# A deeper ring of gathered rows, and two operands moved to PSUM, in a two-part graph network on one core

## The chip, the core and the metric

One core of a Trainium2 chip runs the whole program in one launch. The metric is the device time of one execution in microseconds; lower is better. PE is the matmul engine, DVE the vector engine, ACT the scalar engine, POOL the general engine that also issues indirect DMAs, SP the engine that issues plain DMAs. PSUM has eight banks, written by PE, that DVE and ACT read and write too.

## The reference

There are 12500 nodes with 256 features, and 200000 edges (`src`, `dst`) sorted by `dst`; all in float32. Cut to what is computed:

```python
h = relu(layernorm(x))
h = h @ W_pre + b_pre
for W, b in ((W1, b1), (W2, b2)):          # two graph convolutions, with self loops
    h = h @ W
    h = relu(segment_sum(h[src] * (dinv[src] * dinv[dst])[:, None], dst, n) + b)
x = x + h @ W_post + b_post
h = relu(layernorm(x)); xt = (h @ weight).reshape(n, 4, 64)
# attention over the first 12500 edges
alpha = softmax(leaky_relu(sum(xt[src] * attn_l, -1) + sum(xt[dst] * attn_r, -1), 0.01), axis=1)[:n]
out = x + repeat(einsum('nh,nhd->nd', alpha, xt[dst[:n]]), 4 heads)
```

`dinv` is one over the root of a node's degree, its self loop included.

## The kernel before

The nodes make 98 tiles of 128. The edges make 1563 chunks of 128; 16 chunks are an iteration (98 of them), 8 chunks a half (196 halves).

**Preparation.** Edge lists are read, turned by PE and kept as `idx` (source nodes) and `rel` (place of each destination in its tile). DVE checks that the sorted destinations fit the windows that the fast program takes (`flag_i`); a general program stands in the Else branches and isn't run here. Degrees are counted with matmuls (L771). Then 14 batches of 7 tiles are normalized, multiplied and scaled by `dinv` into `acc`, an array of all 98 tiles in SBUF, and stored as `tab1` in DRAM (`store_batch`). `acc` then already holds the self loops.

**A convolution** (run twice, c = 0 with `tab1`, c = 1 with `tab2`). POOL gathers 128 rows of 1 KB per chunk with one indirect DMA (L498) into `G`, a ring of 32 chunks in groups of 4; from the second round on it waits, per group, until PE has used what lay there (`g_agg`). DVE's `select` (L1063) compares 8 chunks of `rel` with node numbers `iota` and so makes 0/1 matrices `sel`, in a ring of 4 halves. PE multiplies `sel` with `G` (`chunk`, L829) and sums a half in one of four PSUM banks (`sums`), waiting for data per group of 4 chunks. DVE adds a sum to the two tiles that it can touch, each with a mask (`add_sums`, L1226); which two tiles is read from `tile_i` into registers. When a tile is complete, `rows` (L1146) scales it and adds the bias; PE turns it (`turn`), ACT applies relu (L592), PE multiplies (`project`), and ACT writes a row of the second table into `acc` (`table_row`, L597), which SP stores as `tab2` (L379). The second convolution's gathers wait for all of `tab2`. In the second convolution `residual` adds the input (`xin`, loaded by `load_x`, L389) plus `b_post` (L1155) and the product (L1157) into `acc` and takes the moments; ACT and PE then make `xtab` and `ltab`, which SP stores.

**The last stage** takes 14 batches of 7 tiles. SP reads seven window bases into registers (L439) and loads seven windows of `xtab` (L444); PE picks rows from them (L855), POOL gathers `ltab` rows (also L498), ACT takes exponentials (L623), and DVE's `attend` forms the attention output and adds it to `acc` into `ob` (L1205), which SP stores (L430). SP's loop, in order: wait until a window buffer is free, load the windows of batch b + 2, wait for `ob` of batch b, store it.

The iterations of a convolution are loops with registers on PE, DVE, ACT and SP, with four iterations ahead of the loop written out; POOL's program is written out whole. The order of work around a tile is fixed by hand: in iteration i, PE does `project` for tile i - 3 at chunk 6 and `turn` for tile i - 2 at chunk 12; ACT and DVE go by the same lags.

## Time and profile before

| | us |
|---|---|
| median of 3 runs | 4750.65 |
| lowest, highest | 4739.64, 4774.02 |
| profiled execution, own time | 4762.48 |
| span of the profile | 4760.4 |

The profile shows one execution. Busy time is that of an engine's instructions; a matmul's weight load (PEld) is counted apart. "Idle before" is the time that an engine stood before an instruction, and the arrow names what ended it; "issue" means that nothing that the profile shows was waited for.

| engine | busy us | share of the span |
|---|---|---|
| POOL | 3239.9 | 68% |
| PE | 3005.9 | 63% |
| DVE | 1556.0 | 33% |
| ACT | 442.4 | 9% |

### The profile page before, as it was taken

To read this page: it belongs to the slowest core of one execution; us is meant where nothing else is said; L and a number is where in the kernel's file an instruction comes from. 1 tells how busy PE (TensorE), PEld (TensorE's weight loads), DVE (VectorE), ACT (ScalarE), POOL (GpSimd) and SP (SyncE) were. 2 spreads that over 40 slices of the span, in tenths; PEclk is the share of its full clock that TensorE was granted. 3 is DMA by queue.
4 is the path that set the end of the run, shared out by engine and by line. 5 is a ranking of instruction groups with operands and counts; after the bars stand their busy time and mean duration, and the time that the engine had idled before them with its cause. 6 is when DMAs were issued, how large, how long until landed. Compare 5 with 4: busy or idle time off the path is not lost.

```text
span 4760.4 us, 41349 instructions
## 1 busy us (share of the span) xinstructions
PE 3005.9 (63%) x10533; PEld 2189.5 (46%) x10533; DVE 1556.0 (33%) x3675; ACT 442.4 (9%) x1165; POOL 3239.9 (68%) x3237
## 2 busy tenths in 40 slices
PE   6987565555565555555655666666666666666666
PEld 4755344444444444444444444444444444444444
DVE  6555222222222222222222333333333333333348
ACT  0036000000000000000000000000000000000022
POOL 1000777777777777777776777777777777777756
PEclk7569778888878888888887888878877888887875
DMA  1014333333333333333333444444444444444434
GB/s 46 0 63 131 103 106 108 107 108 107 106 108 107 107 107 109 107 107 107 108 106 96 112 113 115 110 115 115 113 112 112 115 115 116 115 114 114 115 91 136
DMA packets 262938, 499.81 MB, mean 105 GB/s; under 512 B 74743, under 2 KB 162857, under 8 KB 262889
## 3 DMA queue, kind: packets, MB, share of 16 engines
q0 software_dynamic: 153184, 410.14, 32.7%
q1 hardware_dynamic: 109706, 89.19, 6.1%
q14 instruction: 38, 0.31, 0.0%
q8 instruction: 10, 0.16, 0.0%
HBM read 447.30 MB, written 51.79 MB: 105 GB/s over the span
## 4 chain that ended last, share of the span: by engine, by line
POOL 56%; issue 19%; PE 14%; DMA 5%; DVE 3%; SPq 1%; ACT 1%; DVEq 0%; ACTq 0%; POOLq 0%
POOL G L498 56%; DMA G<-tab,idx 5%; PE agg L771 5%; PE agg L829 4%; PE pA L725 1%; PE pD L829 1%; PE pA L829 1%; DVE stats L1022 1%; PE pT L719 0%; PE pA L855 0%; DVE sel L1200 0%; ACT h L543 0%; SPq L439 0%; DVE sel L1197 0%; SPq L444 0%
## 5 line engine op out<-in xcount | busy, mean ns | idle before, releaser
L498 POOL DMA_INDIRECT G<-tab,idx x3126 | 3108.9, 995 | 1438.3 <-issue 1396.0
L829 PE MATMUL agg<-G,sel 128*128 128x256 f32 x3136 | 1089.7, 496 | 808.4 <-DMA G<-tab,idx 804.7
L829 PEld LDWEIGHTS agg<-G,sel 128*128 128x128 f32 x3136 | 736.1, 248 | 1097.3 <-DMA G<-tab,idx 737.9
L829 PE MATMUL pD<-G,sel 128*128 128x256 f32 x1568 | 580.0, 518 | 440.9 <-DMA G<-tab,idx 440.5
L829 PE MATMUL pA<-G,sel 128*128 128x256 f32 x1568 | 500.1, 468 | 334.5 <-DMA G<-tab,idx 332.4
L829 PEld LDWEIGHTS pD<-G,sel 128*128 128x128 f32 x1568 | 386.4, 261 | 596.1 <-issue 351.2
L1226 DVE SCALAR_TENSOR_TENSOR acc<-agg,here,acc 128x256 f32 x196 | 94.9, 484 | 1425.2 <-PE agg L829 1425.2
L829 PEld LDWEIGHTS pA<-G,sel 128*128 128x128 f32 x1568 | 346.0, 231 | 454.7 <-DMA G<-tab,idx 284.0
L1063 DVE TENSOR_TENSOR sel<-rel,iota 128x1024 f32<-128x1024 f32 x396 | 482.6, 1220 | 20.5 <-issue 16.6
L1226 DVE SCALAR_TENSOR_TENSOR acc<-pD,here,acc 128x256 f32 x98 | 47.4, 484 | 851.3 <-PE pD L829 851.3
L771 PE MATMUL agg<-sel,ones_b 128*1 128x80 bf16 x1568 | 224.9, 322 | 6.3 <-DVE sel L1078 6.3
L1226 DVE SCALAR_TENSOR_TENSOR acc<-pA,here,acc 128x256 f32 x98 | 47.4, 484 | 520.9 <-PE pA L829 520.9
L771 PEld LDWEIGHTS agg<-sel,ones_b 128*1 128x1 bf16 x1568 | 162.0, 103 | 69.2 <-DVEq L1084 6.7
L597 ACT ACTIVATE acc<-pA,dinv 128x256 f32 (+1 forms) x98 | 46.4, 473 | 1377.2 <-PE pA L725 1377.2
L498 POOL DMA_INDIRECT lg<-ltab,fst x98 | 117.2, 1196 | 61.0 <-issue 59.5
L592 ACT ACTIVATE xin<-pT 128x256 f32<-128x256 f32 x196 | 75.1, 383 | 696.9 <-PE pT L719 696.9
L725 PE MATMUL pX<-Wx,hT 128*128 128x264 f32 x392 | 137.4, 486 | 0.5 <-ACT hT L608 0.5
L719 PE MATMUL pT<-ident,h 128*128 128x128 f32 x392 | 104.6, 362 | 48.4 <-ACT h L543 47.9
L725 PE MATMUL pA<-W2s,xin 128*128 128x256 f32 x392 | 121.2, 440 | 1.1 <-ACT xin L592 1.1
L725 PE MATMUL pA<-Wp,xin 128*128 128x256 f32 x392 | 121.5, 440 | 0.3
L725 PE MATMUL pA<-Wc,hT 128*128 128x256 f32 x392 | 119.7, 433 | 2.9 <-ACT hT L565 2.9
L719 PEld LDWEIGHTS pT<-ident,h 128*128 128x128 f32 x392 | 65.3, 185 | 106.5 <-ACT h L543 79.6
(159 smaller groups left out, 2053.0 us busy)
## 6 DMA issues: line engine op xcount, KB each, us to landing
G<-tab,idx POOLq DMA_INDIRECT x3126, 2.8
xtab<-xin SPq DMA_DIRECT2D x98, 130.0 KB
tab<-acc SPq DMA_DIRECT2D x14, 896.0 KB, 4.1
tab<-acc SPq DMA_DIRECT2D x98, 128.0 KB, 2.6
xin<-in_x_dram SPq DMA_DIRECT2D x97, 128.0 KB
xin<-in_x_dram SPq DMA_DIRECT2D x13, 896.0 KB, 5.0
out_dram<-xin SPq DMA_DIRECT2D x13, 896.0 KB, 4.2
G<-xtab SPq DMA_DIRECT2D x98, 81.2 KB
```

The lines of the kernel that those rows point to most:

```text
L498: return pool.indirect_dma_start(out=to, out_offset=None, in_=table, in_offset=bass.IndirectOffsetOnAxis(ap=index, axis=0))
L592: act.activation(z[:, :, :].rearrange("p k n -> p (k n)"), pT[0][:, 0:D], ACT.Relu).then_inc(c_z, 1)
L597: act.activation(row(t), pA[0][:, 0:D], ACT.Copy, scale=dinv[:, bass.ds(t, 1)]).then_inc(c_out, 1)
L719: ins = pe.transpose(to[:, k * P:(k + 1) * P], of(k), ident[:, :])
L725: ins = pe.matmul(to[:, 0:n], lhsT(k), w[:, k, :], start=(k == 0), stop=(k == KH - 1))
L771: ins = pe.matmul(agg[q % 2][0:1, 0:DWIN], ones_b[:, 0:1], selb[:, q, :, j], start=(j == 0), stop=(j == CPH - 1))
L829: ins = pe.matmul(sums[s], sel[:, at, :], G[:, at, :], start=(j % CPH == 0), stop=(j % CPH == CPH - 1))
L1022: ins = dve.bn_stats(stats[:, m, k, :], of(m, k))
L1063: dve.tensor_tensor(to[:, s * CPH:(s + 1) * CPH, :], rel[:, bass.ds(i * CPI + q * CPH, CPH)].unsqueeze(2).to_broadcast([P, CPH, P]), iota[ ...
L1226: dve.scalar_tensor_tensor(out=row(at + a), in0=sums[s], scalar=mask[:, bass.ds(n, 1)], in1=row(at + a), op0=ALU.mult, op1=ALU.add).then_i ...
```

## The change

- **Ring.** `G` holds 96 chunks in 12 portions of 8; POOL and PE wait once per portion. `acc` shrinks from 98 tiles to a ring of 8 (`row(T)`). SP loads each tile's self loop into it from `tab1` or `tab2` (`load_self`), 8 tiles ahead.
- **What lay in `acc`.** The first table is staged in two buffers `tab` of 7 tiles, the second in `tsb`; the result of `residual` is stored to DRAM as `xres` (`store_res`). In the last stage `load_res` brings it back into `ob`, and `attend` adds in place. SP issues `load_res` of batch b + 2 after the store of batch b has landed.
- **PSUM.** One of the four banks for sums, `pA[1]`, now holds the node numbers (`iota_p`) and the bias row (`bias_p`). `select` and `rows` read them there. Three banks are left for sums.
- **Programs.** The convolutions of PE, DVE, ACT and SP are written out, so a half's two tiles are fixed when the program is built (`first_tile`) and `tile_i` goes; the preparation now checks that each half fits its fixed tiles.
- **`x`** is loaded four tiles ahead into four buffers.

The core of the diff (scratch buffers, semaphores and the general program are left out):

```diff
-CPG = 4
+CPG = 8
...
-HALF = 2
+HALF = 1
...
-SLOTS = 2 * GPI
-LAG = 2
+PORTIONS = 12
+SLOTS = PORTIONS * CPG
+AR = 8
+XR = 4
...
-    SUMS = 4
...
+    SUMS = 3
...
+    xres = nc.dram_tensor("xres", (NP, D), F32).ap()
...
-        acc = sb("acc", [P, TILES, D])
-        accf = acc[:, :, :].rearrange("p t d -> p (t d)")
+        acc = sb("acc", [P, AR, D])
...
-        G = sb("G", [P, RING * CPH, D])
+        G = sb("G", [P, SLOTS, D])
...
-        sums = [bank[:, 0:D] for bank in (agg[0], agg[1], pD, pA[1])]
+        sums = [bank[:, 0:D] for bank in (agg[0], agg[1], pD)]
+        iota_p = pA[1][:, 0:P]
+        bias_p = pA[1][:, P:P + D]
...
-                             acc[:, bass.ds(n * FB, FB), :]).then_inc(p_w[b], 16)
+                             tab[:, b, :, :]).then_inc(p_w[b], 16)
...
             def store_tab2(t):
                 sp.wait_ge(c_out, t + 2)
-                sp.dma_start(tab2[cols(t), :], acc[:, bass.ds(t, 1), :].rearrange("p a d -> p (a d)"))\
-                  .then_inc(c1_w, 16)
+                sp.dma_start(tab2[cols(t), :], tsb[:, t % 2 if isinstance(t, int) else 0, :])\
+                  .then_inc(c1_w[t % 2 if isinstance(t, int) else 0], 16)
...
+            def store_res(t):
+                sp.wait_ge(c_out, t + (TILES + 2))
+                sp.dma_start(xres[cols(t), :], row(t + TILES)).then_inc(c2_r, 16)
+
...
+
+            def load_self(c, t):
+                T = t + c * TILES
+                s = T % AR if isinstance(T, int) else 0
+                sp.dma_start(row(T), (tab2 if c else tab1)[cols(t), :]).then_inc(a_in[s], 16)
+
+            for b in range(2):
...
+                for t in range(AR):
+                    load_self(0, t)
+                for t in range(TILES + 2):
+                    if t + AR < TILES:
+                        sp.wait_ge(c_tmp, t + 1)
+                        load_self(0, t + AR)
+                    if t >= 2:
+                        store_tab2(t - 2)
+                for t in range(XR):
+                    load_x(t, P)
+                for t in range(AR):
+                    if t == 0:
+                        for s in range(2):
+                            sp.wait_ge(c1_w[s], 16 * (TILES // 2 + 1))
+                    sp.wait_ge(c_tmp, t + TILES - AR + 1)
+                    load_self(1, t)
+                for t in range(TILES + 1):
+                    if t < TILES:
+                        store_res(t)
+                        if t + XR < TILES:
+                            load_x(t + XR, LAST if t + XR == TILES - 1 else P)
+                    if t >= 1:
+                        store_x(t - 1)
+                    if t + AR < TILES:
+                        sp.wait_ge(c2_r, 16 * (t + 2))
+                        sp.wait_ge(c2_h, t + 1)
+                        load_self(1, t + AR)
...
+            def load_res(b, q):
+                sp.dma_start(ob[:, q, :, :], xres[bass.ds(b * (FB * P), FB * P), :].rearrange("(t p) d -> p t d", p=P))\
+                  .then_inc(f_res[q], 16)
...
                         load_windows(b + 2, q)
                         sp.wait_ge(f_ob, b + 1)
                         store_out(b, q, FB)
+                        sp.wait_ge(f_out[q], j * 16 + 16)
+                        load_res(b + 2, q)
...
+                    for n in range(HALVES):
+                        H = n + c * HALVES
+                        s = H % PORTIONS
+                        if H >= PORTIONS:
+                            pool.wait_ge(g_agg, H - PORTIONS + 1)
+                        for j in range(min(CPG, C - n * CPG)):
+                            gather(G[:, s * CPG + j, :], table, idx[:, n * CPG + j:n * CPG + j + 1]).then_inc(g_in[s], 16)
...
+                        if n % FB == 0 and not first:
+                            act.wait_ge(p_w[n // FB], 16 * i)
+                        act.activation(tab[:, n // FB, n % FB, :], tsb[:, n % 2, :], ACT.Copy,
                                        scale=dinv[:, bass.ds(i * (2 * FB) + n, 1)]).then_inc(p_tab, 1)
...
+                if isinstance(t, int):
+                    act.wait_ge(c1_w[t % 2], 16 * (t // 2 + 1))
+                else:
+                    act.wait_ge(c1_w[0], t * 16 + 16)
                 act.wait_ge(c_a, t + 2)
-                act.activation(row(t), pA[0][:, 0:D], ACT.Copy, scale=dinv[:, bass.ds(t, 1)]).then_inc(c_out, 1)
+                act.activation(tsb[:, t % 2 if isinstance(t, int) else 0, :], pA[0][:, 0:D], ACT.Copy, scale=dinv[:, bass.ds(t, 1)]).then_inc(c_out, 1)
...
+            def chunk(c, n, j):
+
+                H = n + c * HALVES
+                if j == 0:
+                    pe.wait_ge(g_sel, H + 1)
+                    pe.wait_ge(g_in[H % PORTIONS], landed(H))
+                    if H >= SUMS:
+                        pe.wait_ge(g_add, 2 * (H - SUMS + 1))
+                ins = pe.matmul(sums[H % SUMS], sel[:, H % RING * CPH + j, :], G[:, H % PORTIONS * CPG + j, :],
+                                start=(j == 0), stop=(j == CPH - 1))
+                if j == CPH - 1:
                     ins.then_inc(g_agg, 1)
 
...
+                    for i in range(ITERS + 4):
...
-            dve.wait_ge(s_gate, 1)
-            link(dve.tensor_tensor(gchk[:, 0, :], base_bc[:, :], gchk[:, 1, :], ALU.is_lt))
-            link(dve.tensor_reduce(fsum[:, 1:2], gchk[:, 0, 0:ceil(E, CPG * P)], axis=AX.X, op=ALU.add))
+            dve.wait_ge(s_iota, 3)
+            link(dve.tensor_scalar(tstart, tstart, 0.0, float((TILES - 2) * P), ALU.max, ALU.min))
+            link(dve.tensor_tensor(first_h, hbase, tstart, ALU.subtract))
+            used = ceil(C, CPH)
+            link(dve.scalar_tensor_tensor(out=over[:, 0:HALVES], in0=first_h, scalar=float(2 * P - WIN), in1=first_h,
+                                          op0=ALU.subtract, op1=ALU.mult))
+            link(dve.tensor_reduce(fsum[:, 3:4], over[:, 0:used], axis=AX.X, op=ALU.max))
+            link(dve.tensor_scalar(fsum[:, 1:2], fsum[:, 3:4], 0.0, None, ALU.is_gt))
...
-            def select(to, i, s, q, last):
-
-                dve.tensor_tensor(to[:, s * CPH:(s + 1) * CPH, :],
-                                  rel[:, bass.ds(i * CPI + q * CPH, CPH)].unsqueeze(2).to_broadcast([P, CPH, P]),
-                                  iota[:, :].unsqueeze(1).to_broadcast([P, CPH, P]),
-                                  ALU.is_equal).then_inc(last, 1)
-
...
+            def select(H):
+
+                s, n = H % RING, H % HALVES
+                dve.tensor_tensor(sel[:, s * CPH:(s + 1) * CPH, :],
+                                  rel[:, n * CPH:(n + 1) * CPH].unsqueeze(2).to_broadcast([P, CPH, P]),
+                                  iota_p.unsqueeze(1).to_broadcast([P, CPH, P]), ALU.is_equal).then_inc(g_sel, 1)
...
-                dve.scalar_tensor_tensor(out=tmp[:, b, :], in0=row(t), scalar=dinv[:, bass.ds(t, 1)],
-                                         in1=(b2_bc if c else b1_bc)[:, :], op0=ALU.mult, op1=ALU.add)\
+                dve.scalar_tensor_tensor(out=tmp[:, b, :], in0=row(T), scalar=dinv[:, bass.ds(t, 1)],
+                                         in1=bias_p, op0=ALU.mult, op1=ALU.add)\
...
-                    if not first:
-                        dve.wait_ge(f_out[q], 16 * j)
+                    dve.wait_ge(f_res[q], j * 16 + 16)
                     for k in range(KH):
...
+                        o = ob[:, q, :, k * P:(k + 1) * P].rearrange("p f (r d) -> p f r d", d=DH)
+                        ins = dve.tensor_tensor(o, o, att[:, :, :].unsqueeze(2).to_broadcast([P, FB, P // DH, DH]),
+                                                ALU.add)
                     ins.then_inc(f_ob, 1)
...
+                dve.wait_ge(p_t, TILES)
+                link(dve.tensor_copy(iota_p, iota[:, :]))
+                for H in range(RING):
+                    select(H)
...
+                        dve.wait_ge(c_tmp, TILES)
+                    link(dve.tensor_copy(bias_p, (b2_bc if c else b1_bc)[:, :]))
+                    loaded = 0
+                    for n in range(HALVES):
+                        H = n + c * HALVES
+                        at = first_tile(n)
+                        dve.wait_ge(g_agg, H + 1)
+                        if H:
+                            dve.wait_ge(g_add, 2 * H)
                         for a, mask in enumerate((here, beyond)):
...
+                            T = at + a + c * TILES
+                            if at + a >= loaded:
+                                dve.wait_ge(a_in[T % AR], 16 * (T // AR + 1))
+                                loaded += 1
+                            dve.scalar_tensor_tensor(out=row(T), in0=sums[H % SUMS][:, :], scalar=mask[:, n:n + 1],
+                                                     in1=row(T), op0=ALU.mult, op1=ALU.add).then_inc(g_add, 1)
+                        if H + RING < 2 * HALVES:
+                            select(H + RING)
+                        if n % 2 == 0:
+                            if due(n // 2 - 1) and n // 2 < TILES - 1:
+                                dve.wait_ge(g_add, 2 * H + 2)
+                                rows(c, n // 2 - 1, (n // 2 - 1) % 2, 1)
+                            if c and due(n // 2 - 3):
+                                if n // 2 == 3:
+                                    for s in range(2):
+                                        dve.wait_ge(c1_w[s], 16 * (TILES // 2 + 1))
+                                residual(n // 2 - 3)
+                    dve.wait_ge(g_add, 2 * (c + 1) * HALVES)
+                    for t in (TILES - 2, TILES - 1):
+                        rows(c, t, t % 2, 1)
+                    if c:
+                        for t in range(TILES - 3, TILES):
+                            residual(t)
```

## Rows read from the trace of the kernel before

**Rows 1.** The page, part 4: the chain that ended last, by engine.

```profile
POOL 56%; issue 19%; PE 14%; DMA 5%; DVE 3%; SPq 1%; ACT 1%; DVEq 0%; ACTq 0%; POOLq 0%
```

**Rows 2.** Windows: us, busy time (count) by engine, PEclk, DMA share, GB/s.

```profile
286.00:486.00 200.00, 144.61 (x589) 97.48 (x589) 110.72 (x473) 126.10 (x308) 0.08 (x1) 0.88 0.37 120
486.00:2517.00 2031.00, 1200.72 (x3687) 869.99 (x3688) 437.22 (x678) 80.91 (x189) 1555.11 (x1563) 0.81 0.37 107
...
2532.00:4562.00 2030.00, 1287.46 (x4243) 952.56 (x4244) 688.89 (x1808) 168.64 (x470) 1553.70 (x1563) 0.81 0.45 113
...
4593.00:4760.00 167.00, 103.17 (x280) 75.96 (x280) 128.37 (x166) 53.08 (x162) 117.21 (x98) 0.53 0.47 127
```

**Rows 3.** Groups by line: busy us, mean ns | idle before, releasers.

```profile
L498 POOL DMA_INDIRECT G<-tab,idx x3126 | 3108.9, 995 | 1438.3 <-issue 1396.0 <-PE agg L829 17.4 <-DMA tab<-acc 15.2
...
L1063 DVE TENSOR_TENSOR sel<-rel,iota 128x1024 f32<-128x1024 f32 x396 | 482.6, 1220 | 20.5 <-issue 16.6 <-DMA tab<-acc 3.9
...
L1146 DVE SCALAR_TENSOR_TENSOR xin<-acc,dinv,b_bc 128x256 f32<-128x256 f32 x196 | 96.0, 490 | 48.1 <-DVE acc L1226 47.8
...
L1155 DVE TENSOR_TENSOR tsb<-xin,bp_bc 128x256 f32<-128x256 f32 x98 | 40.7, 416 | 0.3 <-DMA xin<-in_x_dram 0.3
```

**Rows 4.** Timeline of POOL, its first gather.

```profile
485.92 1.10 POOL L498 DMA_INDIRECT G<-tab,idx  x1 [471.46 <-issue]
```

**Rows 5.** Line 498 alone: duration min/median/max; a releaser (us, times).

```profile
L498 POOL DMA_INDIRECT G<-tab,idx x3126: 942/946/1997, 485.9 to 4560.7; - x196
...
  PE agg L829: 17.4, 57
```

**Rows 6.** Timeline, first convolution: start us, us, what [idle before <-releaser].

```profile
999.52 0.48 DVE L1226 SCALAR_TENSOR_TENSOR acc<-agg,here,acc 128x256 f32 x1 [8.32 <-PE agg L829]
999.83 0.95 POOL L498 DMA_INDIRECT G<-tab,idx  x1 [0.30 <-issue]
...
1000.31 1.22 DVE L1063 TENSOR_TENSOR sel<-rel,iota 128x1024 f32<-128x1024 f32 x1
1001.08 1.27 POOL L498 DMA_INDIRECT G<-tab,idx  x1 [0.30 <-issue]
```

**Rows 7.** Timeline of all engines, last stage.

```profile
4643.79 3.19 DVE L1200 TENSOR_REDUCE sel<-sel 128x448 f32<-128x1792 f32 x1
...
4644.88 0.94 POOL L498 DMA_INDIRECT lg<-ltab,fst  x1 [0.30 <-issue]
```

**Rows 8.** The page, part 6: DMA issues, KB each, us to landing.

```profile
tab<-acc SPq DMA_DIRECT2D x14, 896.0 KB, 4.1
tab<-acc SPq DMA_DIRECT2D x98, 128.0 KB, 2.6
...
xin<-in_x_dram SPq DMA_DIRECT2D x13, 896.0 KB, 5.0
```

**Rows 9.** Timeline of DVE in the preparation.

```profile
39.25 0.56 DVE L968 TENSOR_REDUCE G<-G 128x1 f32<-128x391 f32 x1
...
41.24 0.27 DVE L977 TENSOR_SCALAR acc<-acc 128x196 f32<-128x196 f32 x1
```

**Rows 10.** Chain that ended last, in the last stage: start us, us, what.

```profile
4638.48 1.10 DVE xin L1205
4639.79 0.41 SPq L430
4640.53 3.40 SPq L439
4644.15 0.32 SPq L444
...
4647.15 1.87 DMA G<-xtab
...
4659.90 1.10 DVE xin L1205
```

**Rows 11.** Line 430, the store of the output: time to landing.

```profile
DMA to landing us min/median/max: 4.2/4.2/4.5
```

More of the change, by code:

```diff
@@ new lines, in build_gnn @@
+        raw_s, raw_d = part(0, RW).bitcast(I32), part(RW, RW).bitcast(I32)
+        rawf_s, rawf_d = part(2 * RW, RW), part(3 * RW, RW)
+        dstT = part(4 * RW, RW)
+        chk = part(0, 2 * CHUNKS).rearrange("p (a c) -> p a c", a=2)
+        prod = part(2 * RW, KH * 2 * D).rearrange("p (k a d) -> p k a d", k=KH, a=2)
+        over = part(0, CHUNKS)
+        drs = part(0, 3 * TILES).rearrange("p (a t) -> p a t", a=3)
+        degr = Gf[0:TILES, 3 * TILES:3 * TILES + P]
+        assert 2 * CHUNKS <= 2 * RW and KH * 3 * D <= 2 * RW and 3 * TILES + P <= RW
@@ L277, in hold, with landed, row, first_tile @@
             eng.sem_inc(s_passed[name], 1)
-        LEFT = FULL + (REST > 0) - (ITERS - 2) * CPI
-        def gathered(c, u, s):
-            last = (ITERS // 2 - 1) * CPG + min(max(LEFT - s * CPG, 0), CPG)
-            if isinstance(u, int) and u == ITERS // 2 - 1:
-                return 16 * (c + 1) * last
-            return u * (16 * CPG) + (c * last + CPG) * 16
-        LEAD = 4
+        C = FULL + (REST > 0)
+        def landed(H):
+            return 16 * sum(min(CPG, C - n % HALVES * CPG) for n in range(H % PORTIONS, H + 1, PORTIONS))
         def cols(t):
             return bass.ds(t * P, P)
-        def row(t):
-            return acc[:, bass.ds(t, 1), :].rearrange("p a d -> p (a d)")
-        def staged(c, s):
-            return c * (ITERS // 2 + (s < 2)) + 1
-        def iterations(eng, body, peel=False):
-            for i in range(LEAD):
-                body(i, i % 2, i // 2)
-            with eng.Fori(LEAD // 2, ITERS // 2 - peel) as u:
-                for r in range(2):
-                    body(u * 2 + r, r, u)
-            if peel:
-                for r in range(2):
-                    body(ITERS - 2 + r, r, ITERS // 2 - 1)
-        def due(i, lag):
-            return not isinstance(i, int) or 0 <= i - lag < TILES
+        def row(T):
+            return acc[:, T % AR if isinstance(T, int) else 0, :]
+        def first_tile(n):
+            return min(max(n // 2 - (n % 2 == 0), 0), TILES - 2)
+        def due(t):
+            return 0 <= t < TILES
         @block.sync
@@ L531, in _ @@
                     if c:
-                        pool.wait_ge(c1_w, 16 * TILES)
-                    with pool.Fori(0, FULL + (REST > 0)) as k:
-                        hold(pool, "pool", w_idx, k + (c * (FULL + (REST > 0)) + 1))
-                        gather(G[:, 0, :], table, stage[:, 0:1]).then_inc(w_in, 16)
+                        pool.wait_ge(c1_w[0], 16 * (TILES + 1))
+                    with pool.Fori(0, TILES) as t:
+                        with pool.Fori(0, C) as k:
+                            hold(pool, "pool", w_idx, t * C + k + (c * TILES * C + 1))
+                            gather(G[:, 0, :], table, stage[:, 0:1]).then_inc(w_in, 16)
                 attention_rows(False)
@@ L551, in _, with sequence @@
             act.activation(drs[:, 1, :], drs[:, 0, :], ACT.Sqrt).then_inc(s_droot, 1)
-            def sequence(i, last):
+            def sequence(i, first, last):
                 done = i * (2 * FB)
@@ L582, in _ @@
             act.sem_inc(c_out, 1)
+            for s in range(2):
+                act.sem_inc(c1_w[s], 16)
+            act.sem_inc(c2_r, 16)
             act.sem_inc(c2_w, 32)
```

359 lines of the change are left out of this document (136 added, 223 removed).

## The prediction

> **What bounds the kernel now.** I read the chain of work that ended last first: over half of it is POOL and a further fifth is issue time [rows 1], so one engine sets the pace and the question is what it does. The table by stage comes next [rows 2]: each convolution takes 2030 us and holds 1563 gathers, in which POOL is busy 1555 us while PE works 1201 or 1287 us and DVE 437 or 689 us. Both convolutions together are 4061 of the 4760 us. The row of the gathers names what POOL idles for [rows 3]: of 1438 us, 471 passed before the first gather [rows 4] and 15.2 until the last store of `tab2` had landed; the rest is 0.30 us a gather, and the 57 gaps put down to `agg`'s matmuls, 17.4 us together, are no longer than the others [rows 5]. So the ring of 32 chunks never holds POOL back. A gather costs its own time plus a gap of 0.30 us [rows 6], whatever the others do.
>
> What can be won is in the spread of one gather: shortest 942, median 946, longest 1997 ns, and a mean of 995 ns [rows 3, 5]. The timeline shows where the long ones stand [rows 6]. The gather at 999.83 runs beside an add of a sum (PSUM and one SBUF operand) and takes 0.95 us. The one at 1001.08 begins while `select` (two SBUF operands, 1000.31 to 1001.53) still runs and takes 1.27 us. The lost time in each convolution is the busy time less 1563 x 0.946 = 1478.6 us: 76.5 and 75.1 us, **152 us** in all [rows 2, 5]. DVE instructions that read two full rows from SBUF inside the convolutions are `select` (396 of 1.22 us), the scaling in `rows` (196 of 0.49 us, right before or after a `select`) and the first add of `residual` (98 of 0.42 us, second convolution only) [rows 3]. The two convolutions lose the same, so the residual add takes next to nothing today.
>
> **The change, part by part.** *Selection and bias from PSUM.* `select` and `rows` keep their count and size, but their second operand comes from PSUM, so each reads one SBUF operand, as the adds of the sums do that leave a gather at 0.95 us. That removes the 152 us from POOL, the engine on the path, so all of it shortens the span. DVE may run these a little slower or faster from PSUM; with 437 to 689 us busy of 2030 it covers that. The bounds are zero (the select stalls a gather by something other than its second operand) and 152 us (every gather at the median). I take 152, because the adds have the new instructions' shape and are nearest. That it is the write that stalls is spoken against by the reduction of 3.19 us with a single SBUF operand, beside which a gather still takes 0.94 us [rows 7], and by the adds, which write full rows too.
>
> *The residual add that stays.* It still reads two SBUF operands, and its place moves: it now follows two adds, a `select` and a `rows`, behind matmuls that start once a whole portion has landed. A DVE instruction set off by landings keeps a fixed phase to the gathers, so a harmless phase may become a harmful one. Ends: 0 and 98 x 0.42 = 41 us [rows 3]. By chance it covers a gather's start one time in three (0.42 of 1.25 us) and costs half its length: 98 x 0.33 x 0.21 = 7 us. I take **+8**, with the small operations of the normalization.
>
> *Ring of 96 chunks, waits per 8 instead of 4.* Nothing on POOL: it waits for no slot today. PE starts a portion up to 4 gathers later; the slack of 740 us or more per convolution [rows 2] hides it, and the last portion holds 3 chunks before and after, so the end of a convolution is the same.
>
> *Accumulator of 8 tiles.* 196 loads of 128 KB on SP's queue, each issued when a tile's `rows` is done, 7 tiles (some 140 us) ahead of need; a 128 KB transfer lands in about 2.6 us [rows 8]. POOL's gathers take the same time in the second convolution, where the DMA share is already 0.45 against 0.37 [rows 2], so the added traffic costs zero; uncovered, one load would cost 3 us per convolution. Queued behind the new waits on SP are the stores of `tab2` and `x`, which have 20 us per tile. The first table goes through two buffers of 7 tiles: ACT waits for a store of 4.1 us [rows 8] that has one batch, 200/14 = 14 us [rows 2], to land: zero.
>
> *Between the convolutions* POOL stands 15.2 us until the last row of `tab2` has landed [rows 3]. The order of steps there is unchanged, but four loads of `x` are now issued behind the last store where one was: between -1 and +4, I take **+1**.
>
> *Preparation.* DVE drops the compare and reduction of 392 (about 0.56 us each) and six short operations on 196 (about 0.27 us each), and adds five like these, all on the path to the first gather [rows 9]: 5 x 0.3 - 2 x 0.56 - 6 x 0.27 = -1.2, with the gaps **-1.5**; bounds -3 and +2.
>
> *Written-out programs.* POOL's is written out already and shows 0.30 us gaps throughout, so I take zero for the others, which are not on the path; the other end is a rival.
>
> *The last stage pays.* `acc` no longer holds the rows, so each batch is loaded back from `xres` into `ob`. In SP's loop `load_res` first waits until the store from the same buffer has landed, and behind that wait on SP stand the window loads of the next batch. These are on the path now: in the chain [rows 10] the output add at 4638.48 leads to the store at 4639.79, to the reading of seven bases at 4640.53 (3.40 us), to seven issues from 4644.15 and the landing at 4649.02, to PE and ACT, and to the next add but one at 4659.90: 21.42 us for two batches. The store takes 4.2 us to land [rows 11]. The reading of bases now starts when it has landed and `load_res` is issued, at 4639.79 + 4.2 + 0.74 (what a store's issue takes on SP, 4640.53 - 4639.79) against 4640.53 today: 4.2 us more per hop. Windows 3, 5, 7, 9, 11 and 13 wait for stores 0, 2, 4, 6, 8 and 10: 6 hops, **+25**. The load itself (5.0 us for 896 KB [rows 8]) has over 15 us until its add: zero. Bounds: 3 hops' worth (+13) if the other chain's slack takes part, and 6 x 6.3 = +38 if store and load of 896 KB delay each other.
>
> **The sum.** 4762.5 - 152 + 8 + 1 - 1.5 + 25 = 4643.5 us against the profiled execution, whose own time is 11.8 us over the median of the runs (4750.65). Taking that off gives **4632 us**, 2.5% faster.
>
> **The rivals.** *(A) The residual add falls into the gathers' start.* Speaking for it: fixed phases; against: a third of the phases are harmful. Most of the 41 us, say 40: 4664 us.
>
> *(B) The selects still stall POOL, and SP's wait in the last stage alone decides.* Place: SP's loop over batches; price: +25. It decides once less than 25 + 8 of the 152 us is won back, a fifth. For it: no row shows a 128 x 1024 instruction with an SBUF first operand and a PSUM second; against: [rows 6, 7]. With nothing won: 4750.65 + 25 + 1 - 1.5 = 4775 us, slower than before. The skill's sentence on the early probe leads here.
>
> *(C) The written-out programs of PE and DVE must be fetched, and PE becomes the bound.* PE works 1201 or 1287 of 2030 us per convolution, so pauses matter from 740 us, 7.6 us in each of 98 tiles. With 10 us per tile the convolutions would take 1201 + 980 = 2181 and 2267 us, 4751 + 151 + 237 + 25 = 5164 us. Against it: POOL's 3126 gathers in a row, with a mean gap of (1438 - 471 - 15)/3125 = 0.30 us [rows 3, 4]. The Trainium skill, "Advanced Engine Details and Errata", section "ISA Cache", gives 32 KB per engine (128 KB on TensorE) in lines of 256 instructions, which such programs leave; no row here shows a pause from it.
>
> *(D) The change doesn't do what it says*: a program that took its general branch would take many times as long; worked out from the inputs, the first node of each half iteration lies within 18 of its even share, and the fixed pairs of tiles allow 48, so I give this no share.
>
> **How the numbers follow.** Forecast 0.80, A 0.10, B 0.07, C 0.03. The forecast's own span: relief 152, residual 0 to 41, last stage 13 to 38, the rest -4 to +6, and a scatter of the runs shown of -11 to +23 us. The ends do not all fall together; 4600 to 4675 takes in A and leaves out B, C and some of the forecast's edges. A measurement of this kernel can tell about 1% from no change. Faster by over 1% (below 4703): forecast and A, 0.90; within 1%: B, 0.07; slower: C, 0.03.
>
> **What the new profile would show.** Gathers: mean near 948 ns, the longest ones beside the residual add; convolutions of about 1954 and 1962 us; POOL's idle still issue. The last stage about 192 us instead of 167, with SP waiting for the output store. The seam still about 15 us. Wrong would be: gathers of 1.2 us and more beside selects (B), PE with long issue gaps and POOL waiting for it (C), a convolution two shorter by less than convolution one (A), or a last stage whose period stays 21.4 us.

## The result, and the profile after

| | before | after |
|---|---|---|
| median us | 4751.12 (8 runs) | 4636.67 (8 runs) |
| lowest, highest | 4739.64, 4774.02 | 4630.6, 4638.36 |
| profiled execution: span | 4760.4 | 4635.4 |

The ratio is **0.9752**, with a 95% interval of 0.9734 to 0.977: 2.5% faster, 4.7 us from the forecast of 4632. The span fell by 125.0 us. The windows of the new trace (same columns as [rows 2]: us, then busy time of PE, PEld, DVE, ACT, POOL, then PEclk, DMA share, GB/s) show where; they are the two convolutions and the last stage from its first gather of `ltab`.

```profile
483.70:2437.50 1953.80, 1123.90 (x3675) 876.71 (x3676) 426.22 (x678) 80.89 (x189) 1477.92 (x1563) 0.80 0.41 118
2456.50:4413.70 1957.20, 1161.22 (x4230) 919.42 (x4231) 662.68 (x1804) 162.07 (x469) 1481.39 (x1563) 0.79 0.51 131
4449.00:4635.40 186.40, 103.30 (x280) 76.50 (x280) 128.65 (x166) 53.55 (x162) 119.53 (x98) 0.54 0.66 183
```

Against [rows 2], POOL's busy time in the convolutions fell from 1555.11 and 1553.70 to 1477.92 and 1481.39 us, and the convolutions shortened by nearly the same; the last stage grew from 167.0 to 186.4. Cut at the gathers themselves, the account is:

| stretch | before | after | difference | forecast |
|---|---|---|---|---|
| to the first gather | 485.9 | 483.7 | -2.2 | -1.5 |
| convolution 1 | 2031.0 | 1953.8 | -77.2 | -152 + 8 for both |
| between them | 15.19 | 19.01 | +3.8 | +1 |
| convolution 2 | 2029.5 | 1957.2 | -72.3 | |
| last gather to first pick of the last stage | 36.6 | 40.9 | +4.2 | 0 |
| first pick to the end | 162.1 | 180.8 | +18.7 | +25 |
| sum | | | -125.0 | -119.5 |

The lines that answer to [rows 3]: first POOL's gathers and DVE's `select` in the table of groups, then, in the answers on one line, the shortest, median and longest ns of `rows` and of the first add of `residual`.

```profile
L529 POOL DMA_INDIRECT G<-tab,idx x3126 | 2959.4, 947 | 1439.5 <-issue 1436.4
...
L1082 DVE TENSOR_TENSOR sel<-rel,pA 128x1024 f32<-128x1024 f32 x392 | 474.2, 1210 | 0.0
```

```profile
L1164 DVE SCALAR_TENSOR_TENSOR xin<-acc,dinv,pA x196: 472/475/482, 523.5 to 4426.1; 128x256 f32<-128x256 f32 x196
```

```profile
L1174 DVE TENSOR_TENSOR tsb<-xin,bp_bc x98: 415/418/472, 2537.9 to 4435.7; 128x256 f32<-128x256 f32 x98
```

The mean gather fell from 995 to 947 ns. POOL's idle time is the same (1438.3 before, 1439.5 now), and all but 3.1 us of it is issue. `select` takes 1210 ns from PSUM against 1220 from SBUF, `rows` 475 against 490: the new operands cost DVE nothing. The answer on line 529 alone, against [rows 5], has a longest gather of 1221 instead of 1997 ns; the 1.8 us put down to PE are six gaps of the usual 0.30 us, not waits of the ring.

```profile
L529 POOL DMA_INDIRECT G<-tab,idx x3126: 942/946/1221, 483.7 to 4412.8; - x196
...
  PE agg L861: 1.8, 6
```

The first gather, which [rows 4] had at 485.92:

```profile
483.73 1.10 POOL L529 DMA_INDIRECT G<-tab,idx  x1 [468.80 <-issue]
```

The chain by engine, which in [rows 1] was POOL for more than half:

```profile
PE 53%; issue 25%; DVE 19%; DMA 1%; ACT 1%; SPq 1%; POOL 0%; DVEq 0%; ACTq 0%; POOLq 0%
```

This line misleads if it is read alone. PE now waits once for a whole portion, and the profile books that wait as issue: PE's work on a portion begins 2.9 us (median) after the start of the portion's last gather, and a gather takes a median of 2.8 us to land. PE and DVE are busy only 1124 and 426 of 1954 us, while POOL goes from gather to gap to gather without a break. The windows and the gathers' row, not the chain, say who sets the pace.

### The profile page after: what moved, and what is told of

It reads as the page before. It is cut to its first block, busy times and chain, and to the rows that moved or that the text cites. A ratio compares the mean times of both kernels' runs of the same rounds, so it can differ in the third digit from the quotient of the medians.

```text
span 4635.4 us, 34712 instructions
## 1 busy us (share of the span) xinstructions
PE 2814.5 (61%) x10533; PEld 2174.0 (47%) x10533; DVE 1517.5 (33%) x3670; ACT 436.7 (9%) x1165; POOL 3093.2 (67%) x3237
## 4 chain that ended last, share of the span: by engine, by line
PE 53%; issue 25%; DVE 19%; DMA 1%; ACT 1%; SPq 1%; POOL 0%; DVEq 0%; ACTq 0%; POOLq 0%
PE agg L861 26%; PE pD L861 13%; DVE sel L1082 8%; DVE acc L1250 5%; PE pA L759 5%; PE agg L805 5%; PE pT L753 2%; PE pX L759 1%; DVE stats L1040 1%; PE pA L887 0%; DVE sel L1219 0%; POOL G L529 0%; DMA out_dram<-xin 0%; DVE xin L1164 0%; DVE acc L1176 0%
## 5 line engine op out<-in xcount | busy, mean ns | idle before, releaser
L529 POOL DMA_INDIRECT G<-tab,idx x3126 | 2959.4, 947 | 1439.5 <-issue 1436.4
L861 PE MATMUL agg<-G,sel 128*128 128x256 f32 x4192 | 1373.8, 481 | 1095.2 <-issue 993.6
L861 PEld LDWEIGHTS agg<-G,sel 128*128 128x128 f32 x4192 | 988.5, 246 | 1358.7 <-issue 1090.3
L861 PE MATMUL pD<-G,sel 128*128 128x256 f32 x2080 | 683.9, 482 | 539.8 <-issue 493.0
L861 PEld LDWEIGHTS pD<-G,sel 128*128 128x128 f32 x2080 | 491.1, 247 | 671.5 <-issue 536.3
L1250 DVE SCALAR_TENSOR_TENSOR acc<-agg,here,acc 128x256 f32<-128x256 f32 x262 | 126.8, 484 | 1853.1 <-PE agg L861 1852.9
L1082 DVE TENSOR_TENSOR sel<-rel,pA 128x1024 f32<-128x1024 f32 x392 | 474.2, 1210 | 0.0
L1250 DVE SCALAR_TENSOR_TENSOR acc<-pD,here,acc 128x256 f32<-128x256 f32 x130 | 62.9, 484 | 913.6 <-PE pD L861 913.5
L805 PEld LDWEIGHTS agg<-sel,ones_b 128*1 128x1 bf16 x1568 | 162.1, 103 | 68.6 <-DVEq L1102 6.1
L639 ACT ACTIVATE tsb<-pA,dinv 128x256 f32<-128x256 f32 x98 | 46.4, 473 | 1201.4 <-PE pA L759 1201.4
L1250 DVE SCALAR_TENSOR_TENSOR acc<-agg,beyond,acc 128x256 f32<-128x256 f32 x262 | 124.4, 475 | 0.0
```

Source lines behind the costliest of these rows:

```text
L529: return pool.indirect_dma_start(out=to, out_offset=None, in_=table, in_offset=bass.IndirectOffsetOnAxis(ap=index, axis=0))
L639: act.activation(tsb[:, t % 2 if isinstance(t, int) else 0, :], pA[0][:, 0:D], ACT.Copy, scale=dinv[:, bass.ds(t, 1)]).then_inc(c_out, 1)
L805: ins = pe.matmul(agg[q % 2][0:1, 0:DWIN], ones_b[:, 0:1], selb[:, q, :, j], start=(j == 0), stop=(j == CPH - 1))
L861: ins = pe.matmul(sums[H % SUMS], sel[:, H % RING * CPH + j, :], G[:, H % PORTIONS * CPG + j, :], start=(j == 0), stop=(j == CPH - 1))
L1082: dve.tensor_tensor(sel[:, s * CPH:(s + 1) * CPH, :], rel[:, n * CPH:(n + 1) * CPH].unsqueeze(2).to_broadcast([P, CPH, P]), iota_p.unsquee ...
L1250: dve.scalar_tensor_tensor(out=row(T), in0=sums[H % SUMS][:, :], scalar=mask[:, n:n + 1], in1=row(T), op0=ALU.mult, op1=ALU.add).then_inc( ...
```

## The experiments

The first three take parts of the change back.

**Node numbers from SBUF again.**

```diff
-                                  iota_p.unsqueeze(1).to_broadcast([P, CPH, P]), ALU.is_equal).then_inc(g_sel, 1)
+                                  iota[:, :].unsqueeze(1).to_broadcast([P, CPH, P]), ALU.is_equal).then_inc(g_sel, 1)
```

> The changed kernel with one edit: the selects read the node numbers from SBUF again; the bias row stays in PSUM, ring and written-out programs stay. Theory (a DVE instruction with two SBUF operands holds up the start of a gather): the loss returns. One select lasts 1.21 us, a gather comes every 1.25 us; by chance phases a select would cost 1.21 x 1.21 / (2 x 1.25) = 0.59 us, 392 of them 230 us; in the kernel before they cost 152 us together with the scaling. I expect 4636 + 100 to 250, gathers with a mean of 980 to 1025 ns. Rival (ring of 96 chunks, waits per 8 and written-out programs bring the gain): 4637 us within 10, mean near 947 ns.

Measured: 4780.21 us (4772.2 to 4784.85), ratio to before 1.0058 [1.0037, 1.0079]. This one operand is worth 144 us, more than the whole gain; without it the changed kernel is 0.6% slower than before, a small difference but with an interval clear of 1. The answer on line 529 has a longest gather of 2008 ns again, instead of 1221:

```profile
L529 POOL DMA_INDIRECT G<-tab,idx x3126: 942/946/2008, 482.8 to 4555.4; - x196
```

The timeline of DVE and POOL shows the mechanism. First the changed kernel, then this one, at two places:

```profile
2984.61 1.21 DVE L1082 TENSOR_TENSOR sel<-rel,pA 128x1024 f32<-128x1024 f32 x1
2985.03 0.95 POOL L529 DMA_INDIRECT G<-tab,idx  x1 [0.30 <-issue]
2986.28 0.95 POOL L529 DMA_INDIRECT G<-tab,idx  x1 [0.30 <-issue]
```

```profile
2778.70 1.22 DVE L1082 TENSOR_TENSOR sel<-rel,iota 128x1024 f32<-128x1024 f32 x1
2779.30 1.43 POOL L529 DMA_INDIRECT G<-tab,idx  x1 [0.30 <-issue]
...
3111.55 1.22 DVE L1082 TENSOR_TENSOR sel<-rel,iota 128x1024 f32<-128x1024 f32 x1
3111.83 1.75 POOL L529 DMA_INDIRECT G<-tab,idx  x1 [0.30 <-issue]
```

A gather that begins inside a `select` takes 0.95 us when the select's second operand is in PSUM, and 1.43 or 1.75 us when it is in SBUF. The selects end at 2779.92 and 3112.77, the gathers at 2780.73 and 3113.58: 0.81 us after the select both times, and 0.82 at 1001.08 before [rows 6] (select's end 1001.53, gather's end 1002.35). Counted over the trace, 273 gathers of the changed kernel begin well inside a select (0.10 us or more after its start, 0.13 or more before its end), and the longest of them takes 956 ns; here 314 do, with a median of 1305 ns.

**Bias row from SBUF again.**

```diff
-                                         in1=bias_p, op0=ALU.mult, op1=ALU.add)\
+                                         in1=(b2_bc if c else b1_bc)[:, :], op0=ALU.mult, op1=ALU.add)\
```

> The changed kernel with one edit: the scaling in rows reads the bias from SBUF again; the selects stay on PSUM. Theory: 196 instructions of 0.48 us with two SBUF operands; by chance phases 0.48 x 0.48 / 2.5 = 0.09 us each, 18 us, at a fixed phase between 0 and 94 us. I expect 4637 to 4680 us, and any gather over 1 us beside a scaling or a residual add. Rival: no change, mean 947 ns, no long gathers beside the scaling although it often runs at a gather's start.

Measured: 4639.72 us (one run); busy time over 946 ns a gather is 10.6 us against 2.2 in the changed kernel, and 66 gathers begin inside a `rows`, with a median of 1090 ns (68 do in the changed kernel, with a median of 946 ns). So the bias operand stalls in the same way, but is worth only 8.4 us by the trace. The run is just 3 us longer than the changed kernel's median, since its stretch ahead of the first gather happens to take 477.8 us instead of 483.7.

**A ring of 32 chunks in the changed kernel.**

```diff
-PORTIONS = 12
-SLOTS = PORTIONS * CPG
+PORTIONS = 4
+SLOTS = 12 * CPG
```

> The changed kernel with 4 portions (32 chunks) in the ring instead of 12; nothing else. Theory: POOL waits for no slot, since PE is one portion behind: 4637 us within 6. Rival (the deep ring carries the gain, as PE now waits for whole portions): POOL waits for the matmuls of a portion; at one wait of 1 us or more per portion, 392 portions cost 390 us, 5000 us or more.

Measured: 4633.31 us (4632.14 to 4637.83), ratio 0.9753 [0.9735, 0.977]. The ring's depth, for which the accumulator was moved out to DRAM, brings nothing.

**The PSUM part alone, on the kernel before.** The banks for sums become the two of `agg`, so that `pA[1]` is free; ring, accumulator and loops stay as they were. DVE copies the node numbers into the bank once and the bias row ahead of each convolution.

```diff
-        sums = [bank[:, 0:D] for bank in (agg[0], agg[1], pD, pA[1])]
+        sums = [bank[:, 0:D] for bank in (agg[0], agg[1], agg[0], agg[1])]
+        iota_p = pA[1][:, 0:P]
+        bias_p = pA[1][:, P:P + D]
...
-                    pe.wait_ge(g_add, i * 4 + (c * HALVES * 2 + q * 2 + 2))
+                    pe.wait_ge(g_add, i * 4 + (c * HALVES * 2 + q * 2 + 6))
...
-                                  iota[:, :].unsqueeze(1).to_broadcast([P, CPH, P]),
+                                  iota_p.unsqueeze(1).to_broadcast([P, CPH, P]),
...
-                                         in1=(b2_bc if c else b1_bc)[:, :], op0=ALU.mult, op1=ALU.add)\
+                                         in1=bias_p if fast else (b2_bc if c else b1_bc)[:, :],
+                                         op0=ALU.mult, op1=ALU.add)\
...
```

> The kernel before with the PSUM part of the change alone: the sums go round two banks instead of four, and the freed bank holds the node numbers and the bias row that the selects and the scaling read. Ring of 32, looped programs, the accumulator of 98 tiles and the old last stage stay. Theory: the whole gain of the gathers, 152 us less up to 10 for the residual add, and neither the price of the last stage nor of the seams: 4751 - 147 = 4604 us (4590 to 4620), gathers with a mean near 948 ns. Rival (the other parts bring the gain): 4751 us within 20; a rival in between (two banks are too few, PE waits for DVE and POOL for PE): POOL shows waits for matmuls and the time is over 4700 us.

Measured: 4610.33 us (4607.24 to 4611.34), ratio 0.9701 [0.9684, 0.9718], 26.3 us faster than the changed kernel. Its convolutions take 1953.6 and 1956.1 us, its seam 15.1 us, its last stage 162.1 us. So all of the gain is the two operands, and the rest of the change costs 26 us, which the three other terms of the table add up to (3.8 + 4.2 + 18.7 = 26.7).

**The last stage without the wait for the store.** In the changed kernel the rows of `xres` go to a buffer of their own in `G`, so `load_res` need not wait until the store from `ob` has landed.

```diff
-                sp.dma_start(ob[:, q, :, :], xres[bass.ds(b * (FB * P), FB * P), :].rearrange("(t p) d -> p t d", p=P))\
+                sp.dma_start(res[:, q, :, :], xres[bass.ds(b * (FB * P), FB * P), :].rearrange("(t p) d -> p t d", p=P))\
...
-                        sp.wait_ge(f_out[q], j * 16 + 16)
...
```

> The changed kernel, but xres is loaded back into a buffer of its own in the free part of G, so SP issues the load right behind the store and doesn't wait for the store to land. Theory: the reading of the seven bases then stands behind the store again and takes 3.3 to 3.4 us as in the kernel before (it ended as the store landed), instead of 0.9 to 1.5 us; a hop over two batches is 21.4 + 0.74 (one more issue) = 22.2 us instead of 24.3 to 24.8, six hops: 14 us less, 4622 us (4617 to 4627). Rival 1 (the wait for the landing is all of the price and the reading is short whatever stands before it): hops of 20 us, bound by POOL's or DVE's work, 26 us less, 4610. Rival 2 (the load's traffic beside the windows is the price): nothing gained, 4633 or more.

Measured: 4626.01 us (4620.45 to 4627.94), ratio 0.9724 [0.9705, 0.9744]. From first pick to end 171.9 us instead of 180.8; a hop (store to the store after next) takes 22.5 to 23.2 us, against 24.0 to 25.0 with the wait and 21.1 to 22.2 before. So the wait is the mechanism, but half of the loss stays without it: the issue of `load_res` now stands between the store and the reading of the bases, which begins 1.28 us after the store's issue (4497.53 to 4498.81) instead of 0.74, and lasts 3.91 us there instead of 3.40. The reading grew back at once, as the answers on its line show (ns, shortest/median/longest), for the kernel before, the changed one and this one:

```profile
L439 SPq TENSOR_LOAD <-tbase_i x14: 1128/3324/3470, 4592.0 to 4726.4; - x14
```

```profile
L460 SPq TENSOR_LOAD <-tbase_i x14: 932/1476/1500, 4448.0 to 4602.3; - x14
```

```profile
L462 SPq TENSOR_LOAD <-tbase_i x14: 1126/3647/3909, 4447.8 to 4590.7; - x14
```

**The ends of the convolutions.** In the changed kernel PE takes the last full half in two groups of 4 chunks, and the two selects that stand ahead of the last `rows` go behind them.

```diff
-                    pe.wait_ge(g_in[H % PORTIONS], landed(H))
+                    if n == HALVES - 2:
+                        pe.wait_ge(g_half[c], 64)
+                    else:
+                        pe.wait_ge(g_in[H % PORTIONS], landed(H))
...
+                if j == 4 and n == HALVES - 2:
+                    pe.wait_ge(g_in[H % PORTIONS], landed(H))
...
-                        if H + RING < 2 * HALVES:
+                        if H + RING < 2 * HALVES and n < HALVES - 2:
...
```

> The changed kernel with the waits of the last full half of each convolution split in two (PE starts its first 4 chunks when they have landed), and the two selects at the end of the first convolution moved behind the last two scalings. Theory: the seams grew since PE starts the last full half only after all its 8 chunks (3 to 4 us each) and since a select of 1.2 us stands before the scaling: between the convolutions 19.0 becomes 15 us, from the last gather to the first pick of the last stage 40.9 becomes 37 us: 4637 - 8 = 4629 us. Rival (the four loads of x issued behind the last store delay its landing): the seams stay 19 and 41 us.

Measured: 4624.31 us (4622.84 to 4630.66), ratio 0.9727 [0.9707, 0.9748]. The seam is back at 14.91 us and the way from the last gather to the first pick at 37.2 us: 7.8 us together. Of the 12.4 us by which the median fell, another 4.2 lie ahead of the first gather (479.6 us instead of 483.7), which this edit doesn't touch: over all kernels here that stretch takes between 477.8 and 486.5 us.

**The bases first, on the kernel before.** SP reads the seven bases of the next batch before it issues a store instead of behind it; its loop is written out for that.

```diff
+                at = bases(2)
-                with sp.Fori(0, BATCHES // 2 - 1) as j:
+                for j in range(BATCHES // 2 - 1):
...
-                        load_windows(b + 2, q)
+                        load_windows(at, q)
+                        if b + 3 < BATCHES:
+                            at = bases(b + 3)
```

> The kernel before with SP's loop of the last stage written out and the seven bases of the windows after next read before the store of the output instead of behind it. Theory: a register read from SBUF on SP waits for the data of the store issued before it; put ahead of the store it takes 0.5 to 1.5 us instead of 3.4. The hop falls from 21.4 us to what is late next, POOL's 14 gathers of 1.196 + 0.30 us = 20.9 us or DVE's 19.4 us: 3 to 12 us less in six hops, 4739 to 4748 us. Rival (the reading takes 3.4 us by itself): reads of 3.4 us, and the time within 3 us of 4751.

Measured: 4748.49 us (4739.01 to 4771.72, 11 runs), ratio 0.9994 [0.9981, 1.0008]. The reading is short now:

```profile
L439 SPq TENSOR_LOAD <-tbase_i x14: 925/1472/1498, 4602.0 to 4726.7; - x14
```

yet nothing is won: the hops start at 19.1 to 19.4 us, and from the fourth on are 20.7, then 22.1 to 22.3, longer than the 21.4 of before. The same edit on top of the PSUM part:

> Both together on the kernel before: the PSUM part alone (4610 us) and the bases read ahead of the store. 4610 less the same 3 to 12 us: 4598 to 4607 us, under both kernels of the comparison and under every run so far. If the two parts shared their gain it would stay 4610.

Measured: 4609.86 us (4608.38 to 4610.92), ratio 0.9694 [0.9675, 0.9713], the time of the PSUM part alone, with the same hops (19.3, later 22.1). The chain of this kernel from 4500 to 4560 us, and the row of the gathers of `ltab` in the last stage:

```profile
by line: POOL lg L506 59.9%; issue 21.9%; DMA lg<-ltab,fst 15.0%; DVE sm L1191 1.0%; DVE sm L1192 1.0%; DVE sm L1195 1.0%; DVE sr L1194 1.0%; ACT fst L627 0.9%; ACT fst L626 0.4%; POOLq L512 0.4%; DVEq L1188 0.3%; ACT sm L631 0.3%; ACTq L62
```

```profile
L506 POOL DMA_INDIRECT lg<-ltab,fst x92 | 115.5, 1255 | 28.7 <-issue 26.5 <-ACT fst L627 2.2
```

With SP's delay gone, POOL is what the last stage waits for, and its gathers take a mean of 1255 ns there, where an undisturbed one takes 945 (the mean of before, 1196 ns, was long as well). So the next kernel treats them as the convolutions were treated.

**The last stage's operands in PSUM too.** On top of the last kernel: attention weights, attention output and the small select's node numbers in PSUM.

```diff
+        alpha_p = pT[0][:, 0:FB * HEADS].rearrange("p (f h) -> p f h", h=HEADS)
+        iota_w = pT[0][:, P:P + WIN]
+        att_p = pT[1][:, 0:FB * DH].rearrange("p (f d) -> p f d", f=FB)
...
-                    chain(dve.tensor_tensor(sm[:, 4, :, :], sm[:, 3, :, :],
+                    chain(dve.tensor_tensor(alpha_p, sm[:, 3, :, :],
...
-                            att[:, :, :].unsqueeze(2).to_broadcast([P, FB, P // DH, DH]), ALU.add)
+                            att_p.unsqueeze(2).to_broadcast([P, FB, P // DH, DH]), ALU.add)
...
```

> The kernel b_psum_bases, and in the last stage the attention weights, the attention output and the node numbers of the small select are kept in PSUM, so that DVE's large operations there read one operand from SBUF instead of two. In b_psum_bases two batches take 19.3 us at first and 22.1 us later, while the chain of the last stage goes through POOL's gathers of ltab. Theory, that these gathers are stalled by the two SBUF operands as those of the convolutions were: 14 gathers of 0.95 us with a gap of 0.30 us make 17.5 us per two batches, the period falls to what DVE takes, about 19.5 us, and six periods save 2.2 to 2.6 us each: 4594 to 4598 us. Rival, that the gathers of ltab are long for another reason (the 14 batches' landings, or the windows' loads beside them): the period stays at 22 us, 4610 us.

Measured: 4601.97 us (4597.3 to 4603.21), ratio **0.9678** [0.9658, 0.9698]. The hops are 19.3 to 19.5 us to the last but two, and first pick to end is 150.0 us instead of 161.6, so the theory holds for the gathers. The chain of the same stretch goes through DVE, and no gather of `ltab` is longer than 957 ns:

```profile
by line: DVE pT L1212 37.8%; DVE sel L1209 20.3%; issue 16.4%; DVE xin L1217 11.8%; DVE sm L1195 2.2%; DVE sr L1206 2.1%; DVE pT L1207 2.1%; DVE sr L1197 1.9%; DVE sr L1205 1.9%; DVE sm L1194 1.1%; DVEq L929 0.9%; DVEq L1179 0.8%; DVEq L127
```

```profile
L509 POOL DMA_INDIRECT lg<-ltab,fst x98: 938/944/957, 4440.1 to 4571.6; - x98
```

The time is 4 us above the expectation's upper end, on a chip where the kernel before had a median of 4757.09 us instead of 4750; the profiled span is 13.0 us shorter than without this edit, but the median, which says more, 7.9 us, as the profiled execution is the fastest of the four. The two ratios' intervals overlap, since the runs of before scatter; the kernels' own runs (4608.4 to 4610.9 and 4597.3 to 4603.2) don't.

**`b_post` in PSUM as well.**

```diff
-                chain(dve.tensor_tensor(tsb[:, 0, :], xin[:, 0, 0, :], bp_bc[:, :], ALU.add), more)
+                chain(dve.tensor_tensor(tsb[:, 0, :], xin[:, 0, 0, :], post_p if fast else bp_bc[:, :], ALU.add), more)
...
```

> The same as b_psum_last, and the row b_post that the first add of the residual takes lies in PSUM too, so that no operation of two full SBUF rows stands beside the gathers of either convolution. The gathers of the second convolution of b_psum lose about 3 us beside this add. Theory: about 3 us less than b_psum_last, 4591 to 4595 us, and the mean gather at 946 ns in both convolutions. Rival, that the residue in the second convolution has nothing to do with this operand: the same time as b_psum_last.

Measured: 4600.27 us (4598.59 to 4600.68), ratio 0.9672 [0.9652, 0.9692], not to be told from the kernel above and 5 us above the expectation's upper end. The stalls do go (what gathers of 960 ns and more take beyond 945 adds up to 0.2 us instead of 2.7), but the median gather is 947 instead of 946 ns and the seam 16.4 instead of 15.0 us in this execution, which takes it back there. Both of these kernels beat before, after and the PSUM part alone.

## Why the prediction was right, and which terms were off

- **The reason was right.** Two SBUF operands of DVE stall POOL's gathers; moved to PSUM, they don't. Forecast 152 less 8, measured 149.5 us in the profiled executions. Rival B falls (4780 us with one operand moved back); so does, for these gathers, its source, the sentence on the early probe in the Trainium skill's "SBUF — State Buffer", "Who interferes with whom". The same section's rule for two SBUF inputs against a GpSimd instruction that reads SBUF agrees with the rows of selects and gathers above. The Trainium skill's same page, "Summary: rules for kernel authors", has the one of the two that comes second block until the first is done; here a gather that comes second ends 0.81 to 0.83 us after the select and not its full 0.946.
- **The residual add, +8, was sized too high.** The gathers lose about 3 us in the second convolution: 19 of them begin well inside this add, with a median of 1059 ns. Rival A needed most of 98.
- **"The end of a convolution is the same" is the step that failed**, and with it the +1 of the seam. (The four loads of `x`, for which the +1 stood, cost nothing: with them still in place the edit of the ends brings the seam back to 14.91 us.) The last portion holds 3 chunks as before, but the last full half waits for all 8 chunks instead of 4, so PE still has a half to do; and a `select` of the next convolution stands ahead of the last `rows`. First before, then after, from the last gather of the first convolution on:

```profile
2516.01 0.95 POOL L498 DMA_INDIRECT G<-tab,idx  x1 [0.30 <-issue]
...
2521.44 1.89 PE L829 MATMUL pA<-G,sel 128*128 128x256 f32 x8
...
2524.41 0.88 DVE L1146 SCALAR_TENSOR_TENSOR xin<-acc,dinv,b_bc 128x256 f32<-128x256 f32 x2
...
2532.15 1.38 POOL L498 DMA_INDIRECT G<-tab,idx  x1 [15.19 <-DMA tab<-acc]
```

```profile
2436.56 0.95 POOL L529 DMA_INDIRECT G<-tab,idx  x1 [0.30 <-issue]
...
2445.02 1.89 PE L861 MATMUL agg<-G,sel 128*128 128x256 f32 x8
...
2447.75 1.21 DVE L1082 TENSOR_TENSOR sel<-rel,pA 128x1024 f32<-128x1024 f32 x1
...
2448.88 0.87 DVE L1164 SCALAR_TENSOR_TENSOR xin<-acc,dinv,pA 128x256 f32<-128x256 f32 x2
...
2456.52 0.94 POOL L529 DMA_INDIRECT G<-tab,idx  x1 [19.01 <-issue]
```

  PE's last matmuls end 6.4 us after the last gather's end before, 9.4 us now; the last `rows` begin 7.5 and 11.4 us after it. That is +3.8 at the seam, and +4.2 at the end of the second convolution, for which nothing was put down. Undoing both gave 7.8 us back.
- **The last stage: right place, wrong size.** SP does wait for the store, as forecast, on 6 hops; each costs 3.1 us and not 4.2. The chain of after in the last stage, to be held against [rows 10]:

```profile
4498.83 4.23 DMA out_dram<-xin
4503.23 0.40 SPq L468
4503.86 1.49 SPq L460
4505.52 0.33 SPq L465
...
4508.55 2.96 DMA G<-xtab
...
4522.36 1.10 DVE xin L1224
4523.62 4.16 DMA out_dram<-xin
```

  From the store's issue to the reading of the bases: 0.74 us before, 5.03 now, the 4.2 of the forecast. But the reading itself takes 1.49 instead of 3.40, now that the store has landed; and beside the load of `xres`, whose 896 KB take 5.6 us to land, the windows land in 2.96 us (2.56 to 3.19 over the hops) instead of 1.87. 4.3 - 1.9 + 0.7 to 1.3 is 3.1 to 3.7; the six hops are 2.8 to 3.4 longer. The forecast moved a row of 3.40 us unchanged without asking what it had waited for. The store's landing is as in [rows 11]:

```profile
DMA to landing us min/median/max: 4.1/4.2/4.2
```

- **Preparation:** -2.2 against -1.5, not to be resolved, since that stretch varies by 8.7 us between kernels of these runs.
- **Zeros.** The ring's depth is worth nothing (4633 us with 32 chunks). The written-out programs cost nothing that shows: rival C would have left POOL waiting for PE, and POOL's idle time is issue and no longer than before. The loads of self loops raise the DMA share from 0.37 and 0.45 to 0.41 and 0.51 without a longer gather.
- **From profile to median.** The forecast took 11.8 us off, the distance of the profiled execution of before from its median; after's profiled execution (4637.21 us) is half a microsecond from its median. The terms were 5.5 us too pessimistic, this one 11.3 us too optimistic, and with the rounding the forecast came out 4.7 us low (the terms add up to 4643.0; the 4643.5 written was half a microsecond off). That the two misses went opposite ways, so that the total came out nearer than the larger of them, is luck. The second is probably a double count: if the profiled execution of before was long because more of its gathers were stalled, its 11.8 us were in the 152 already. The scatter itself fits the mechanism: runs of kernels whose selects stall gathers lie within 34 us (before), 33 us (bases first) and 13 us (node numbers from SBUF), all the others within 2 to 8 us. The two profiled executions that have the old selects fit it too: of the 9.2 us between 4762.48 (before) and 4771.72 (bases first), the gathers' time over 946 ns makes up all (151.7 and 161.2 us). That the scatter comes from which gathers happen to begin inside a select was not tried by itself.

## What to carry to other kernels

Where POOL's gathers set the pace, look at the spread of one gather, not at POOL's idle time, and at which DVE instruction runs as the long ones begin; moving one of its two SBUF operands to a spare corner of PSUM was worth 144 us here, and the deeper ring nothing. A change that makes room for itself by moving data to DRAM is to be priced at its ends, where the pipeline drains and where a queue waits for its own store; here the room was not needed. And before a duration is moved to another place, ask what it was waiting for.

## What the runs showed of the hardware that was not expected

- **Only the start of a gather is exposed.** Stalled gathers end 0.81 to 0.83 us after the select, whenever they began, and undisturbed ones take 0.946 us: from some 0.13 us after its start on (0.946 less 0.81 to 0.83), a gather is not held up by a select. With the node numbers from SBUF, 276 selects begin 0.13 us or more after the start of a gather that is still running: these gathers take 942 to 957 ns, and the selects 1.21 to 1.22 us, so neither is longer.
- **A register read on SP behind its own store takes 2.7 to 3.9 us, and 0.92 to 1.5 us otherwise.** Before, the reading at 4640.53 returned at 4643.93, and the store issued at 4639.79 landed at 4643.95; with the reading ahead of the store it takes a median of 1.47 us. A load of the same 896 KB doesn't hold the read: in the changed kernel it stands right behind `load_res`, which is still under way, and takes 0.93 to 1.5 us. In the kernel without the wait it stands behind both, and the read at 4498.81 returned at 4502.72, as the store landed (4502.52) and 2.6 us ahead of the load (4505.33). So the read goes with the store and not with whatever is ahead of it; why a store holds it stays open.
- **Stalls hide behind other waits.** Gathers of `ltab` were long before as well, but became the chain only when SP's delay was gone; taking that away alone gained nothing, and both together took the last stage from 162.1 to 150.0 us. The last stage's operands in PSUM without the bases first were not run.
